# The first nucleus step's gather in three split-precision terms, with its halves made on GpSimd and its tie rows made per tile

**Trace summary.** The page is one execution under the profiler, slowest core; times in us unless marked ns, Lnnn a source line. Parts: engine busy times, 40 slices in busy tenths (PEclk is TensorE's granted clock), DMA queues, the critical chain, the costliest instruction groups (busy, mean ns, idle before and its releaser), DMA issues. The chain is left out here.

```text
span 1052.7 us, 13706 instructions
## 1 busy us (share of the span) xinstructions
PE 905.4 (86%) x4599; PEld 730.1 (69%) x4599; DVE 724.1 (69%) x1793; ACT 413.1 (39%) x733; POOL 38.8 (4%) x101
## 2 busy tenths in 40 slices
PE   3998999977899979999687879978987999874885
PEld 2787888867799978899675658867763444333774
DVE  4654478874466644677648863235899999998996
ACT  3202655515333323333265244324778800043343
POOL 0000000000000000100003100001000000000000
PEclk9998999997999989999969989989997999895998
DMA  8200000000000000000031100003230221100001
GB/s 332 75 1 1 25 1 1 0 1 1 1 1 0 0 21 2 1 0 0 14 95 29 56 1 1 20 1 95 66 99 1 78 60 55 55 1 1 1 0 53
DMA packets 42897, 32.68 MB, mean 31 GB/s; under 512 B 3218, under 2 KB 40796, under 8 KB 42844
## 3 DMA queue, kind: packets, MB, share of 16 engines
q1 hardware_dynamic: 42844, 32.02, 9.9%
HBM read 30.63 MB, written 1.39 MB: 30 GB/s over the span
## 5 line engine op out<-in xcount | busy, mean ns | idle before, releaser
L840 PE MATMUL out<-feat,adj_t 128*128 128x256 f32 (+1 forms) x374 | 82.6, 380 | 1.5 <-DVE x_rows L1195 1.5
L840 PEld LDWEIGHTS out<-feat,adj_t 128*128 128x128 f32 x374 | 70.6, 189 | 12.3 <-DVE x_rows L1195 1.9
L631 ACT ACTIVATE act_out<-e_rows,small 128x1354 f32<-128x1354 f32 x48 | 67.7, 1415 | 18.4 <-DVE small L1471 18.4
L1025 PE MATMUL scores<-feat_fb,adj_strip 128*128 128x512 f32 x154 | 68.4, 600 | 0.0
L1164 DVE TENSOR_TENSOR strip_lo_buf<-tmp,strip_hi_buf 128x1408 fp32r<-128x1408 f32 x22 | 35.8, 1626 | 33.8 <-ACT strip_hi_buf L507 33.8
L1025 PEld LDWEIGHTS scores<-feat_fb,adj_strip 128*128 128x128 f32 x154 | 29.8, 194 | 38.1 <-issue 38.1
L870 PE MATMUL out<-u_rows_a,adj_strip 128*128 128x256 f32 x242 | 54.9, 384 | 0.0
L870 PE MATMUL out<-h_rows,adj_strip 128*128 128x256 f32 x242 | 53.9, 379 | 0.0
L665 ACT ACTIVATE e_strip<-e_rows,small 128x1354 f32 (+1 forms) x22 | 31.3, 1421 | 53.3 <-DVE kept_tile L1791 20.6
L870 PEld LDWEIGHTS out<-u_rows_a,adj_strip 128*128 128x128 f32 x242 | 46.0, 194 | 6.1
L870 PEld LDWEIGHTS out<-h_rows,adj_strip 128*128 128x128 f32 x242 | 45.2, 190 | 5.7
(11 more groups left out here) (398 smaller groups left out, 2163.1 us busy)
## 6 DMA issues: line engine op xcount, KB each, us to landing
adj_strip<-in_adjT SPq DMA_DIRECT2D x22, 704.0 KB, 4.7
adj_t<-in_adjT SPq DMA_DIRECT2D x11, 704.0 KB, 12.2
u_weights<-in_L_gnn_U SPq DMA_DIRECT2D x8, 256.0 KB, 4.2
x_rows<-in_x SPq DMA_DIRECT2D x2, 512.0 KB, 4.0
tmp<-in_L_gnn_W_stack SPq DMA_DIRECT2D x2, 512.0 KB, 3.7
out_rows<-y_rows SPq DMA_DIRECT2D x2, 512.0 KB
tmp<-in_L_gnn_U SPq DMA_DIRECT2D x2, 256.0 KB, 2.9
x_rows<-in_x SPq DMA_DIRECT2D x1, 384.0 KB, 6.0
```

Of the source, the lines that this page charges most:

```text
L631: act.activation(ACT_OUT[:, k, :], E[:, t, :], func, bias=nudged[:, t:t + 1], accum_out=[relu_sum, sign_sum][k][:, t:t + 1]).then_inc(act_ ...
L840: ins = pe.matmul(bank[:, 0:n], AT[:, j, cols(t)], features[:, j, 0:n], start=(j == 0), stop=(j == NT - 1))
L1025: pe.matmul(t_bank(t), ADJ[:, (NT + t) % 2, j, :], FG[:, j, :], start=False, stop=False)
```

**Timings so far.**

| what | value |
| --- | --- |
| time, median of 3 runs (lowest to highest) | 1056.48 us (1054.48 to 1057.88) |
| the profiled execution: its time, its span | 1054.55 us, 1052.7 us |
| busy over the span: PE, PEld, DVE, ACT, POOL | 905.4, 730.1, 724.1, 413.1, 38.8 us |
| 618.7 to 624.8 us, start of A0's keep loop: span; PE busy; granted clock | 6.10; 4.44 us; 0.53 |
| 624.8 to 690.5 us, rest of that loop: span; PE, PEld, DVE, ACT busy; granted clock | 65.70; 63.29, 56.25, 19.50, 24.84 us; 1.00 |
| 293.6 to 380.0 us, third layer's loop, whose gather is in three split terms: span; PE busy; granted clock | 86.40; 83.84 us; 1.00 |

**Computes.**

```python
def _adj_from_feats(Xa, W1, W2, W3):
    Q = Xa @ W1
    K = Xa @ W3
    logits = Q @ W2 @ K.T / TAU
    idx = jnp.argsort(-logits, axis=1)
    vals = jnp.take_along_axis(logits, idx, axis=1)
    csum = jnp.cumsum(jax.nn.softmax(vals, axis=1), axis=1)
    k_i = jnp.sum(csum < P_NUC, axis=1) + 1          # P_NUC = 0.9
    ...                                              # keep the k_i largest of each row
    masked = jnp.where(keep, logits, -jnp.inf)
    return jax.nn.softmax(masked, axis=1)

for s in range(STEPS):                               # STEPS = 2
    A = _adj_from_feats(Xa, W1, W2, W3)
    Xf = Rf @ Xf
    Xb = Rb @ Xb
    Xa = A @ Xa
    Z = Z + (Xf @ U1[s] + Xb @ U2[s] + Xa @ U3[s])
```

**Modification.** In step A0 the gather is no longer one fp32 matmul for each block but three fp32r matmuls: high part of the strip times high part of the rows, low times high, high times low. The high part of the strip is ScalarE's copy (now into `SH`, fp32r), the low part a new VectorE subtraction for each tile (`lo_kept`, 128x1408, one step behind the keep). The two halves of the rows, `HH` and `HL`, are made once on GpSimd (a copy and a subtraction over 128x2816), in the memory of the query and key strips `TQH` and `TQL`, as soon as all scores of A0 have been made. What shared that memory moves: the tie markers are made for each tile in the ties branch of A0, and the staging rows of the first products go to `L1S`. TensorE waits for `h_split` before the loop, and a turn also waits for the low part two tiles earlier. Step A1 computes as before.

```diff
--- before.py
+++ after.py
@@ -205,7 +205,12 @@
             FT_A = sb("s_turned_a", [P, S_FIRST, KB, P], F32, scope)
             gam = sb("gamma_bcast", [P, D], F32, scope)
             bet = sb("beta_bcast", [P, D], F32, scope)
-        tie_row = [L1S[:, b, 0:N] for b in range(2)]
+        free_fg = FG[:, S_FIRST:, :].rearrange("p t d -> p (t d)")
+        tie_rows = {"A0": [free_fg[:, b * NP:b * NP + N] for b in range(2)],
+                    "A1": [L1S[:, b, 0:N] for b in range(2)]}
+        tie_row = tie_rows["A1"]
+        HH, HL = (q[:, :, :].rearrange("p a n -> p (a n)").rearrange("p (t d) -> p t d", d=D) for q in (TQH, TQL))
+        s_rows = [FR, L1S[:, 0, 0:2 * D].rearrange("p (b d) -> p b d", b=2)]
         kept_t = [TMP[:, :], ET2[:, :]]
         RC = UA[:, :, 0:NCAND]
         cand_out = TMP[:, 0:NT * NCAND].rearrange("p (t c) -> p t c", t=NT)
@@ -435,6 +441,10 @@
                 pool.wait_ge(q_staged, SCO[name] + NT)
                 if name == "A0":
                     pool.wait_ge(h_rows, 2 * NT)
+                    pool.wait_ge(scored, SCO["A0"] + NT)
+                    pool.tensor_copy(HH, H[:, :, :]).then_inc(h_split, 1)
+                    pool.wait_ge(h_split, 1)
+                    pool.tensor_tensor(HL, H[:, :, :], HH.bitcast(F32), ALU.subtract).then_inc(h_split, 1)
                     pool.tensor_copy(Y[:, :, :], H[:, :, :]).then_inc(y_from_h, 1)
                     pool.wait_ge(ld_late, 32)
                     pool.tensor_tensor(X[:, :, :], X[:, :, :], bet[:, :].rearrange("p (a d) -> p a d", a=1).broadcast_to(
@@ -653,7 +663,8 @@
                 def step(t, b):
                     wait(act, strip_turned, SCO[name] + t + 1)
                     wait(act, gathered, GA[name] + t - 1)
-                    act.activation(ADJ[:, b, :, :], turned_a[b], ACT.Copy).then_inc(strip_hi, 1)
+                    act.activation(SH[:, b, :, :] if name == "A0" else ADJ[:, b, :, :], turned_a[b],
+                                   ACT.Copy).then_inc(strip_hi, 1)
                 return step
 
             def diff_row(name):
@@ -662,7 +673,7 @@
                 def step(t, b):
                     wait(act, kept, KEEP[name] + t)
                     wait(act, row_diff, KEEP[name] + t)
-                    act.activation(tie_row[1], E[:, bass.ds(t, 1), :], ACT.Identity, bias=lifted[:, bass.ds(t, 1)],
+                    act.activation(tie_rows[name][1], E[:, bass.ds(t, 1), :], ACT.Identity, bias=lifted[:, bass.ds(t, 1)],
                                    scale=LIFT).then_inc(row_diff, 1)
                 return step
 
@@ -671,7 +682,7 @@
                 act.wait_ge(s_gathered, t + 1)
                 if t >= 2:
                     act.wait_ge(s_turned, t - 1)
-                act.activation(FR[:, t % 2, :], s_bank(t)[:, 0:D], ACT.Copy).then_inc(s_scaled, 1)
+                act.activation(s_rows[t < S_FIRST][:, t % 2, :], s_bank(t)[:, 0:D], ACT.Copy).then_inc(s_scaled, 1)
 
             def turned_s(t):
 
@@ -703,8 +714,8 @@
                                accum_out=rsum[:, bass.ds(t, 1)]).then_inc(cand_exped, 1)
 
             pipeline(act, (0, exp_a(SCO["A0"])), (0, exp_cand))
+            act.wait_ge(projected, PJ["L3q"] + NT)
             first_order(0, S_FIRST)
-            act.wait_ge(projected, PJ["L3q"] + NT)
             act.wait_ge(limit_ready, 1)
             pipeline(act, (0, diff_row("A0")), (1, strip_of_turned("A0")))
             split_w("L3a", WH[:, :, 0:2 * D], raw[:, :, 0:2 * D])
@@ -865,9 +876,8 @@
                 def step(t, b):
                     wait(pe, strip_hi, STR[name] + t + 1)
                     wait(pe, gather_read, GA[name] + t - 1)
-                    rows = H if name == "A0" else UA
                     for j in range(NT):
-                        ins = pe.matmul(OUT[b][:, 0:D], ADJ[:, b, j, :], rows[:, j, :], start=(j == 0), stop=(j == NT - 1))
+                        ins = pe.matmul(OUT[b][:, 0:D], ADJ[:, b, j, :], UA[:, j, :], start=(j == 0), stop=(j == NT - 1))
                     ins.then_inc(gathered, 1)
                 return step
 
@@ -906,6 +916,8 @@
                 def step(t, b):
                     wait(pe, kept, KEEP[name] + t + 1)
                     wait(pe, strip_hi, STR[name] + t - 1)
+                    if name == "A0":
+                        wait(pe, strip_lo, STR[name] + t - 1)
                     for j in range(NT):
                         ins = pe.transpose(turned_a[b][:, j, :], kept_t[b][:, j * P:(j + 1) * P], ident[:, :])
                     ins.then_inc(strip_turned, 1)
@@ -994,7 +1006,8 @@
                 if t >= 2:
                     pe.wait_ge(s_copied, t - 1)
                 for k in range(KB):
-                    ins = pe.transpose(OUT[t % 2][:, k * P:(k + 1) * P], FR[:, t % 2, k * P:(k + 1) * P], ident[:, :])
+                    ins = pe.transpose(OUT[t % 2][:, k * P:(k + 1) * P],
+                                       s_rows[t < S_FIRST][:, t % 2, k * P:(k + 1) * P], ident[:, :])
                 ins.then_inc(s_turned, 1)
 
             def project_s(t):
@@ -1072,7 +1085,11 @@
                     for t in range(NT):
                         gather_t(t)
                     raised(name, 0)
-                pipeline(pe, (0, turn_a(name)), (1, gather_whole(name)))
+                if name == "A0":
+                    pe.wait_ge(h_split, 2)
+                    pipeline(pe, (0, turn_a(name)), (1, gather(name, (0, HH, HL, D))))
+                else:
+                    pipeline(pe, (0, turn_a(name)), (1, gather_whole(name)))
                 if name == "A0":
                     pe.wait_ge(w_lo, WPREP["L3a"])
                     pe.wait_ge(gather_read, GA["A0"] + NT)
@@ -1660,8 +1677,10 @@
                     if own < NT:
                         set_limit()
                     for t in range(own):
-                        dve.tensor_scalar(EQ[:, t, :], E[:, t, :], upper[:, t:t + 1], 0.0, ALU.is_equal, ALU.add,
-                                          accum_out=ties[:, t:t + 1]).then_inc(m, 1)
+                        if name == "A0" and t:
+                            dve.wait_ge(m, m4 + t)
+                        dve.tensor_scalar(counts if name == "A0" else EQ[:, t, :], E[:, t, :], upper[:, t:t + 1], 0.0,
+                                          ALU.is_equal, ALU.add, accum_out=ties[:, t:t + 1]).then_inc(m, 1)
                     dve.wait_ge(m, m4 + own)
                     if own < NT:
                         dve.wait_ge(tie_mark, 2 * (NT - own))
@@ -1695,12 +1714,12 @@
                             dve.scalar_tensor_tensor(out=kept_t[t % 2][:, 0:N], in0=E[:, t, :], scalar=cut[:, t:t + 1],
                                                      in1=E[:, t, :], op0=ALU.is_gt, op1=ALU.mult,
                                                      accum_out=strict[:, t:t + 1]).then_inc(g, 1)
-                        for t in range(NT):
+                        for t in range(NT if name == "A1" else 0):
                             dve.tensor_scalar(EQ[:, t, :], E[:, t, :], cut[:, t:t + 1], None,
                                               ALU.is_equal).then_inc(g, 1)
                         dve.tensor_copy(upper, cut).then_inc(g, 1)
                         dve.memset(tied, 1.0).then_inc(g, 1)
-                        dve.wait_ge(g, b1 + 2 * NT + 2)
+                        dve.wait_ge(g, b1 + (2 if name == "A1" else 1) * NT + 2)
                     s = tie_step[name]
                     dve.reciprocal(acc, upper).then_inc(s, 1)
                     dve.tensor_tensor(qlim, target, strict, ALU.subtract).then_inc(s, 1)
@@ -1711,16 +1730,31 @@
                     dve.tensor_tensor(qlim, qlim, tied, ALU.add).then_inc(s, 1)
                     dve.wait_ge(s, 5)
 
+                counts, verdict = tie_rows[name]
+
+                def lo_kept(t, b):
+                    wait(dve, strip_hi, STR["A0"] + t + 1)
+                    wait(dve, gathered, GA["A0"] + t - 1)
+                    lo(SL[:, b, :, :], turned_a[b], SH[:, b, :, :]).then_inc(strip_lo, 1)
+
                 def drop_ties(t):
 
                     s = tie_step[name]
-                    dve.tensor_tensor_scan(tie_row[0], EQ[:, t, :], EQ[:, t, :], 0.0, ALU.add,
-                                           ALU.max).then_inc(s, 1)
-                    dve.wait_ge(s, 5 + 2 * t + 1)
+                    if name == "A0":
+                        wait(dve, strip_turned, SCO[name] + t - 1)
+                        tie = kept_t[t % 2][:, 0:N]
+                        dve.tensor_scalar(tie, E[:, t, :], upper[:, t:t + 1], None, ALU.is_equal).then_inc(s, 1)
+                        base_ = 5 + 3 * t + 1
+                        dve.wait_ge(s, base_)
+                    else:
+                        tie = EQ[:, t, :]
+                        base_ = 5 + 2 * t
+                    dve.tensor_tensor_scan(counts, tie, tie, 0.0, ALU.add, ALU.max).then_inc(s, 1)
+                    dve.wait_ge(s, base_ + 1)
```

(14 more changed lines are left out.)

**After the run.** The edit cost 0.6% of the run time.

The changed kernel takes 1063.33 us (median of 11 runs, 1059.53 to 1068.23), the kernel before, run beside it, 1056.8 us (median of 11 runs, 1053.66 to 1060.09). The ratio is 1.006, with a 95% interval of 1.0045 to 1.0075: slower by 0.6%. The profiled execution has a span of 1058.9 us, where that of before had 1052.7 us.

What follows compares the result with a forecast made beforehand. The prediction took TensorE to bound step A0's keep loop. A gain of 7.9 us, less 1.5 us for the first low part and 1.0 us for the slow clock, gave 5.4 us: 1051.0 us, range 1047.5 to 1055.0 us.

Steps and rivals of the forecast that it cites:

- The step that failed: Before step A0's keep loop: GpSimd's two new operations, about 2.5 and 6.2 us, end some 25 us before it, costing nothing.
- the strongest way to the other side: VectorE's search from 585 us: GpSimd's work halves its speed for 12 us, kernel near 1063 us; slower outcome chance 0.07.
- The loop's gain: Step A0's keep loop: three-term gather cuts a tile from 5.96 to 5.24 us; 11 tiles give back 7.9 us.
- The bound by TensorE: Step A0's keep loop: TensorE is the limit, busy 63.29 of 65.70 us, and stays so after the change.
- the room for VectorE's low part: Each tile of the keep loop: the added 1.63 us fits, VectorE working some 4 us of each 5.24 us.
- 5.4 us net: Whole forecast gain: 7.9 us from the keep loop, less 1.5 and 1.0 us lost at its start.
- the first low part: Start of the keep loop: the first gather waits for copy and low part until about 626.2 us, losing 1.5 us.
- the slow clock: Start of the keep loop: the new gap may keep TensorE's 0.53 clock low for part of the first gather, about 1 us.

**Why the prediction was wrong.**

It forecast 1051.0 us (1047.5 to 1055.0) and the kernel came out at 1063.33 us against 1056.8 us before, slower where a gain was forecast.

**The main cause is that GpSimd's long operations hold VectorE's search.** The change adds a copy and a subtraction over 128x2816 on GpSimd at 580.12 us, and pushes its old copy and addition behind them, so GpSimd works until 597.43 us. VectorE's search, which sets when the keep loop can begin, starts at 584.49 us. Three of its instructions then last 4.40, 1.73 and 6.18 us instead of 0.17 to 0.35 us, each to the end of a GpSimd operation, and the loop begins 10.90 us later (11.33 us, counted from the search's start). With GpSimd's load alone added to the kernel before, and nothing else of the change, the time was 1066.54 us against 1055.68 us. With the same work kept on GpSimd but moved to where VectorE runs MAX8 on PSUM, the changed kernel took 1050.42 us, faster than the kernel before, and its search was as short as before (33.71 us to the loop, against 33.74 us).

**The step that failed** is the one on GpSimd: the prediction said that its two operations "end some 25 us before the loop: not on the path". Their end came as forecast (588.86 us), but the prediction compared it with the start of the loop, and not with what VectorE does meanwhile. VectorE's search lies on the path, and what holds the search is on the path too. The prediction named a slower search as the strongest way to the other side, near 1063 us, but gave any slower outcome a chance of only 0.07, and it had another mechanism: half speed for 12 us. The runs show no slower rate: one instruction stands until the GpSimd operation that runs is over, and some kinds are not touched at all. That the kernel did end near 1063 us is luck. Half speed during 12 us would lose 6 us and end near 1057 us; the prediction took all 12 us as lost. And the measured time has other terms in it, a larger gain in the loop and a second loss behind a branch, both below.

The row that should have raised the chance was in plain view: in the kernel before, GpSimd's 6.17 us addition began at 577.70 us and ended 1.05 us before the search's first TENSOR_SCALAR, so that it never met the search. That it cost nothing beside MAX8 on PSUM says nothing about instructions on SBUF. The Trainium skill, in "SBUF — State Buffer", section "Who interferes with whom", gives the rule: an instruction of VectorE with two SBUF inputs contends with a GpSimd instruction that reads SBUF, `tensor_scalar` can enter a mode that takes the shared ports, `tensor_reduce` never contends, and whichever comes second "fully blocks". The trace agrees in each of these: TENSOR_TENSOR and SCALAR_TENSOR_TENSOR on SBUF held for 1.56 and 5.83 us, TENSOR_SCALAR for 4.23 us, TENSOR_REDUCE at its usual 0.46 us. That TENSOR_SCALAR was in such a mode here is not shown; the trace shows only that it was held.

**The loop's gain** was forecast by the right mechanism and slightly too small. A tile was forecast at 5.24 us and took 5.15 us, from 5.96 us: the gather in three terms took 3.96 us (forecast 3.93 us), and the turns 1.19 us, where the forecast kept their 1.31 us. The bound by TensorE and the room for VectorE's low part were right: PE was busy for all 52.62 us from the first gather to 690 us. From the first keep to the last scaling the loop became 7.04 us shorter, where the prediction had 5.4 us net.

**The start of the loop** was forecast to lose 1.5 us for the first low part and about 1.0 us for the slow clock. From the first keep to the first gather it took 7.8 us, where it had taken 6.1 us: 1.7 us lost. The slow clock cost the first gather nothing in the changed kernel, which had a granted clock of 1.00 from that gather on. It did cost some 1.5 us in the changed kernel with GpSimd's work moved earlier, where two terms of the first gather took 2.68 and 1.90 us instead of 1.55 and 1.48 us, at a granted clock of 0.71. Why the clock rose later there stays open.

**What the prediction did not have at all** is 2.41 us behind a branch in step A1, 260 us after the change acts. VectorE stands 2.92 us instead of 0.51 us there. With 48 instructions added to the kernel before in a branch that is not taken, and nothing else, the idle time there grew from 1.28 to 3.53 us, in one execution: the wait depends on code that never runs, and so on the layout of the program.

The sum of what was measured is 10.90 - 7.04 + 2.41 - 0.42 + 0.35 = 6.2 us, the difference of the two profiled spans (the last two terms are small differences elsewhere). Without the first term the change would be a gain, as the kernel with the work moved shows.

**What to carry to other kernels.**

Before putting a long operation on an idle GpSimd, list what VectorE does from its start to its end. If instructions that read two SBUF operands, or a TENSOR_SCALAR on SBUF, lie on the path there, expect what was seen here: one of them stood to the end of each GpSimd operation, however short it was itself. Move the work to where VectorE does what was not held here: MAX8 on PSUM, reductions, memsets. And when one engine's program grows, look again at the waits behind its branches, even far from the change.

**What the runs showed of the hardware.**

- A VectorE instruction of 0.17 us can last 4.40 us beside a GpSimd operation of 6.13 us: the hold lasted to that operation's end. When GpSimd's operations follow each other closely, the next one catches the next such instruction: in the changed kernel the SCALAR_TENSOR_TENSOR began 0.11 us after GpSimd's addition, and was held for all the rest of it. MAX8 on PSUM (16 in 2.54 us), TENSOR_REDUCE (0.46 us) and MEMSET (0.07 us) ran beside GpSimd at their usual speed. All operations of GpSimd that held VectorE read and wrote SBUF.
- GpSimd itself kept its time: its addition took 6.14 us while it held a VectorE instruction, and 6.17 us in the kernel before, where it held none.
- A jump over code that is not taken cost VectorE 0.51 us of issue in two kernels with the old program (the kernel before, and GpSimd's load alone, where VectorE's program is the same) and 2.76 to 2.99 us in four kernels whose VectorE program is longer. The first instruction queue's 28 packets carry 0.46 MB, about 16 KB each, the second's 25 packets 0.20 MB, about 8 KB each. The Trainium skill says in "Runtime: NRT & Kernel Launch", section "Terms", that instruction memory is "refilled in 16 KiB blocks"; the first queue's packet size agrees, the second's does not, and it was the second queue that had one packet more with the unused code. A jump out of the blocks at hand would explain the wait, but that the wait is such a refill is not shown: the runs show only that it depends on code that never runs.
